# One gather in 56 of a graph kernel fetched row by row on two other queues

### Which function is being tuned?

```python
# layer 0
edge_input = concat([x[dst], x[src], edge_attr, u_edge], axis=1)
edge_messages = relu(edge_input @ W1.T + b1)
aggregated = segment_sum(edge_messages, dst, num_segments=6250)
y = relu(concat([x, aggregated, u_expanded], axis=1) @ W2.T + b2)
x = layernorm(x + y)
# layer 1
h = relu(concat([x[src], x[dst], edge_attr], axis=-1) @ msg_w1 + msg_b1)
messages = h @ msg_w2 + msg_b2
aggregated = segment_sum(messages, dst) / max(counts, 1)
updated = relu(concat([x, aggregated], axis=-1) @ upd_w1 + upd_b1) @ upd_w2 + upd_b2
x = layernorm(x + updated)
```

### What was edited?

In each layer, for groups 22, 36, 50, ... 386 (one in 14, 27 in all) the fourth of the four gathers is left out. Its 128 rows come in 128 DMAs of one row each, into a tile `Qx` of two halves: 56 on SyncE's queue, four per group, and 72 on ScalarE's, six per group, beginning eight groups ahead. Each reads its index from `ixr` into a register. VectorE adds such a group in two pieces, 384 columns from the ring and 128 from `Qx`. The ring has 11 groups instead of 12, and so 9 are gathered ahead instead of 10. The last group's gathers are cut to its 320 valid edges: three gathers, the third of 64 rows. Eleven `trial` gathers of other sizes and tables are placed behind the gathers ahead of the edge blocks, eight in layer 0 and three in layer 1, into slots of the ring that are not yet in use, and GpSimd waits for them to land.

```diff
-R_EA, R_PB, R_BC, R_Q, R_ST, R_S, R_M, R_PT = 2, 4, 2, 12, 3, 6, 3, 4
+R_EA, R_PB, R_BC, R_Q, R_ST, R_S, R_M, R_PT = 2, 4, 2, 11, 3, 6, 3, 4
...
+HP, HO = 14, 22
+ROWS_SP, ROWS_ACT = 4, 6
+NH = len(range(HO, NG - 1, HP))
+SPLIT = HP * ROWS_SP
+SIZES = (16, 64, 96, 112, 120, 124, 126, 127)
...
+        def by_rows(g):
+            return g >= HO and (g - HO) % HP == 0 and (g - HO) // HP < NH
+
+        def tiles(g):
+            return -(-VALID // P) if g == NG - 1 else J - by_rows(g)
...
+        def row_loads(e, l, engine, s, g, n, lo, hi):
+            h, r = g // HP, g % HP
+            p0, p1 = lo + r * n, min(lo + (r + 1) * n, hi)
+            if h >= NH or p0 >= p1:
+                return
+            if r == 0:
+                e.wait_ge(es[l]["ix"], 16 * (h + 1))
+                if h >= 2:
+                    e.wait_ge(es[l]["tt"], (h - 2) * HP + HO + 1)
+            _, rows_at = nc.values_load_multi_w_load_instructions(
+                ixr[0:1, h % 2, p0:p1], engines=[engine], min_val=0, max_val=N - 1,
+                skip_runtime_bounds_check_because="an index of a node, which the gathers use as it is")
+            for p, at in zip(range(p0, p1), rows_at):
+                e.dma_start(Qx[p:p + 1, h % 2, :], tabQ[l][bass.ds(at, 1), :]).then_inc(s[h % 2], 16)
+
+        def trial(e, k, rows, table):
+            w = table.shape[1]
+            at = (PF * J + k) * D
+            to = Qr[0:rows, at:at + w] if table.dtype == F32 else Qr[0:rows, at:at + w // 2].bitcast(BF16)
+            e.indirect_dma_start(to, None, table, bass.IndirectOffsetOnAxis(ap=srcE[0:rows, 0, 0:1], axis=0)).then_inc(s_trial, 16)
+
         def gathers(e, l, g0, g1):
             for g in range(g0, g1):
                 if g >= R_Q:
                     e.wait_ge(es[l]["tt"], g - R_Q + 1)
-                for j in range(J):
-                    e.indirect_dma_start(Q[:, g % R_Q, j, :], None, tabQ[l][:, :],
-                                         bass.IndirectOffsetOnAxis(ap=srcE[:, g, j:j + 1], axis=0)).then_inc(es[l]["q"][g % R_Q], 16)
+                for j in range(tiles(g)):
+                    p = VP if g == NG - 1 and j == VJ else P
+                    e.indirect_dma_start(Q[0:p, g % R_Q, j, :], None, tabQ[l][:, :],
+                                         bass.IndirectOffsetOnAxis(ap=srcE[0:p, g, j:j + 1], axis=0)).then_inc(es[l]["q"][g % R_Q], 16)
...
                 gathers(e, 0, 0, PF)
+                for k, rows in enumerate(SIZES):
+                    trial(e, k, rows, tabQ[0][:, :])
+                e.wait_ge(s_trial, 16 * len(SIZES))
... (SyncE, per group)
-                            base = e.value_load(baseI[0:1, g:g + 1], min_val=0, max_val=N - 1)
+                            _, (base,) = nc.values_load_multi_w_load_instructions(
+                                baseI[0:1, g:g + 1], engines=[mybir.EngineType.SP], min_val=0, max_val=N - 1,
+                                skip_runtime_bounds_check_because="an edge's destination, which is a node")
                             e.dma_start(PB[0:K, g % R_PB, :], tabP[l][bass.ds(base, W), :].rearrange("w (h d) -> (w h) d", d=D)).then_inc(v_pb[g % R_PB], 16)
+                            row_loads(e, l, mybir.EngineType.SP, v["rS"], g, ROWS_SP, 0, SPLIT)
... (ScalarE, per group)
                         for g in range(NG):
+                            row_loads(e, l, mybir.EngineType.Activation, v["rA"], g, ROWS_ACT, SPLIT, P)
                             e.wait_ge(v_tt, g + 1)
... (VectorE, per group)
-                                e.tensor_tensor(M[:, g % R_M, :, :].rearrange("p j d -> p (j d)"), bank[g % R_C][:, :],
-                                                Q[:, g % R_Q, :, :].rearrange("p j d -> p (j d)"), ALU.add).then_inc(v_tt, 1)
+                                n = (J - by_rows(g)) * D
+                                m = M[:, g % R_M, :, :].rearrange("p j d -> p (j d)")
+                                last = e.tensor_tensor(m[:, 0:n], bank[g % R_C][:, 0:n], Qr[:, g % R_Q * J * D:g % R_Q * J * D + n], ALU.add)
+                                if by_rows(g):
+                                    h = (g - HO) // HP
+                                    e.wait_ge(v["rS"][h % 2], 16 * SPLIT * (h // 2 + 1))
+                                    e.wait_ge(v["rA"][h % 2], 16 * (P - SPLIT) * (h // 2 + 1))
+                                    last = e.tensor_tensor(m[:, n:], bank[g % R_C][:, n:], Qx[:, h % 2, :], ALU.add)
+                                last.then_inc(v_tt, 1)
... (between the layers)
                     gathers(e, 1, 0, PF)
+                    trial(e, 0, P, tabQ[1].rearrange("n (a d) -> (n a) d", a=4))
+                    trial(e, 1, P, tabQ[1].rearrange("n (a d) -> (n a) d", a=2))
+                    trial(e, 2, P, tabP[0][:, :])
+                    e.wait_ge(s_trial, 16 * len(SIZES) + 48)
```

More of the change, by code:

```diff
@@ L41 @@
 NBIG = 11904
+HP, HO = 14, 22
[3 more added lines that the diff above has]
+SIZES = (16, 64, 96, 112, 120, 124, 126, 127)
+VALID = E - (NG - 1) * GE
+VJ, VP = VALID // P, VALID % P
 WALL = ("wq0", "wp0", "wc0", "wu0", "w2x", "w2a", "w2u", "wq1", "wp1", "wc1", "mwT", "uwx", "uwa", "uw2")
@@ L83, in build @@
         Q = Qr[:, :].rearrange("p (r j d) -> p r j d", r=R_Q, j=J)
+        Qx = sb("Qx", [P, 2, D])
+        ixr = sb("ixr", [1, 2, P], I32)
         X = sb("X", [P, NB, D])
@@ L130, in build @@
             v.update((n, sem(f"{n}{l}")) for n in ("C", "st", "s", "cn", "tt", "rl", "A", "ag"))
-            v.update((n, sem(f"{n}{l}")) for n in ("gg", "gsc"))
+            v.update((n, sem(f"{n}{l}")) for n in ("gg", "gsc", "ix"))
+            v.update((n, sems(f"{n}{l}_", 2)) for n in ("rS", "rA"))
             es.append(v)
@@ L136, in build @@
                "C": v["C"], "d": v["st"], "dT": v["s"], "h": v["tt"], "G": v["rl"], "Gs": v["A"], "done": v["ag"]} for v in es]
+        s_trial = sem("s_trial")
         s_tabQ = [sems(f"s_tabQ{l}_", R_PT) for l in range(2)]
@@ L199, in pieces_sync, with q_count @@
                 e.dma_start(node_rows(tabP[l], c), P3[:, c % R_PT, 0:n, :]).then_inc(s_tabP[l][c % R_PT], 16)
+        def by_rows(g):
+            return g >= HO and (g - HO) % HP == 0 and (g - HO) // HP < NH
+        def tiles(g):
+            return -(-VALID // P) if g == NG - 1 else J - by_rows(g)
+        def q_count(g):
+            return 16 * sum(tiles(i) for i in range(g % R_Q, g + 1, R_Q))
+        def row_loads(e, l, engine, s, g, n, lo, hi):
[17 more added lines that the diff above has]
+            e.indirect_dma_start(to, None, table, bass.IndirectOffsetOnAxis(ap=srcE[0:rows, 0, 0:1], axis=0)).then_inc(s_trial, 16)
         def gathers(e, l, g0, g1):
@@ L217, in build @@
         RQB = 4
-        VALID = E - (NG - 1) * GE
-        VJ, VP = VALID // P, VALID % P
         def x_load(e, i):
@@ L522, in _ @@
                     with e.If(ok):
+                        e.dma_start(ixr[0:1, 0, :], a["srcH"][0:1, :]).then_inc(v["ix"], 16)
                         for g in range(NG):
@@ L536, in _ @@
                                 e.wait_ge(v_C, g - R_PB + 1)
-                            base = e.value_load(baseI[0:1, g:g + 1], min_val=0, max_val=N - 1)
+                            _, (base,) = nc.values_load_multi_w_load_instructions(
+                                baseI[0:1, g:g + 1], engines=[mybir.EngineType.SP], min_val=0, max_val=N - 1,
+                                skip_runtime_bounds_check_because="an edge's destination, which is a node")
                             e.dma_start(PB[0:K, g % R_PB, :], tabP[l][bass.ds(base, W), :].rearrange("w (h d) -> (w h) d", d=D)).then_inc(v_pb[g % R_PB], 16)
+                            row_loads(e, l, mybir.EngineType.SP, v["rS"], g, ROWS_SP, 0, SPLIT)
+                            h = g // HP + 1
+                            if g % HP == HP // 2 and h < NH:
+                                if h >= 2:
+                                    e.wait_ge(v_rl, (h - 1) * HP)
+                                e.dma_start(ixr[0:1, h % 2, :], a["srcH"][h:h + 1, :]).then_inc(v["ix"], 16)
                     with e.Else():
@@ L583, in _ @@
                                 e.wait_ge(v_C, g + 1)
-                                e.wait_ge(v_q[g % R_Q], 64 * (g // R_Q + 1))
+                                e.wait_ge(v_q[g % R_Q], q_count(g))
                                 if g >= R_M:
                                     e.wait_ge(v_A, g - R_M + 1)
-                                e.tensor_tensor(M[:, g % R_M, :, :].rearrange("p j d -> p (j d)"), bank[g % R_C][:, :],
-                                                Q[:, g % R_Q, :, :].rearrange("p j d -> p (j d)"), ALU.add).then_inc(v_tt, 1)
+                                n = (J - by_rows(g)) * D
[7 more added lines that the diff above has]
+                                last.then_inc(v_tt, 1)
                             if l == 1 and i % 16 == 15 and i // 16 < NC:
@@ L895, in laid_out @@
```

(1 more changed line is left out.)

### What did one profiled run look like?

How to read it: one execution, slowest core, us unless ns; L and a number is a source line. 1 busy time by engine, 2 the same in 40 slices (tenths; PEclk the granted TensorE clock), 3 DMA queues, 4 the chain that set the end, 5 groups by cost and what they waited for, 6 DMA issues and landing times. The chain is left out here.

```text
span 4140.8 us, 53825 instructions
## 1 busy us (share of the span) xinstructions
PE 3377.1 (82%) x16906; PEld 3172.6 (77%) x16906; DVE 1671.7 (40%) x3965; ACT 591.0 (14%) x1005; POOL 2977.3 (72%) x3156
## 2 busy tenths in 40 slices
PE   6998888888888888788779878878787787887886
PEld 4997787777878778787759877777777787777773
DVE  4544444444444444444445343434333333333333
ACT  1111111111111111111321111111111111111113
POOL 4777777777777777777267777777777777777771
PEclk6555555555555555555755555555555555555556
DMA  6554444444444444444155444444444444444431
GB/s 224 162 163 135 140 130 142 146 133 140 131 140 143 139 140 130 140 139 141 50 160 172 141 140 140 130 140 130 141 143 137 140 131 140 140 142 140 131 118 33
DMA packets 286577, 569.11 MB, mean 137 GB/s; under 512 B 165416, under 2 KB 197523, under 8 KB 248976
## 3 DMA queue, kind: packets, MB, share of 16 engines
q1 hardware_dynamic: 185326, 357.82, 25.9%
q0 software_dynamic: 100096, 205.20, 19.1%
q10 hardware_dynamic: 866, 2.56, 0.2%
HBM read 545.86 MB, written 19.45 MB: 137 GB/s over the span
## 5 line engine op out<-in xcount | busy, mean ns | idle before, releaser
L206 POOL DMA_INDIRECT Qr<-tabQ,srcE x3128 | 2956.5, 945 | 1078.4 <-issue 969.9
L615 PE MATMUL bank<-wall,BIG 128*128 128x128 f32 x6256 | 1596.3, 436 | 36.1 <-DMA BIG<-in_eaT 36.1
L628 PE MATMUL bank<-BIG 128*128 128x42 f32 x6256 | 1458.9, 413 | 13.1 <-ACT BIG L557 13.1
L615 PEld LDWEIGHTS bank<-wall,BIG 128*128 128x128 f32 x6256 | 1419.4, 331 | 36.5 <-DMA BIG<-in_eaT 36.5
L628 PEld LDWEIGHTS bank<-BIG 128*128 128x128 f32 x6256 | 1419.7, 331 | 13.7 <-ACT BIG L557 13.7
L587 DVE TENSOR_TENSOR BIG<-bank,Qr 128x512 f32<-128x512 f32 x782 | 540.0, 690 | 2094.3 <-issue 1772.2
L619 PE MATMUL bank<-BIG 126*128 126x128 bf16 x3128 | 484.0, 310 | 650.5 <-DVE BIG L570 648.4
L557 ACT ACTIVATE BIG<-BIG 128x512 f32<-128x512 f32 x782 | 492.4, 630 | 3363.2 <-DVE BIG L587 3363.2
L619 PEld LDWEIGHTS bank<-BIG 126*128 126x128 bf16 x3128 | 341.9, 141 | 773.9 <-DVE BIG L570 746.0
L570 DVE TENSOR_TENSOR BIG<-bank,BIG 126x512 bf16<-126x512 f32 x782 | 534.5, 684 | 38.4 <-DMA BIG<-in_dstR 38.1
L576 DVE TENSOR_TENSOR BIG<-bank,relE 128x168 f32<-128x168 f32 x782 | 252.2, 323 | 0.0
(11 more groups left out here) (94 smaller groups left out, 486.2 us busy)
## 6 DMA issues: line engine op xcount, KB each, us to landing
BIG<-in_eaT SPq DMA_DIRECT2D x196, 1024.0 KB, 5.6
BIG<-in_dstR SPq DMA_DIRECT2D x96, 1008.0 KB
Qr<-tabQ,srcE POOLq DMA_INDIRECT x3128
BIG<-tabP SPq DMA_DIRECT2D x782, 31.5 KB
tabP<-BIG SPq DMA_DIRECT2D x24, 384.0 KB, 2.8
tabQ<-BIG SPq DMA_DIRECT2D x24, 256.0 KB, 3.5
X<-in_xN SPq DMA_DIRECT2D x1, 3136.0 KB, 12.0
out<-BIG SPq DMA_DIRECT2D x12, 256.0 KB, 2.3
```

Of the source, the lines that this page charges most:

```text
L206: e.indirect_dma_start(Q[:, g % R_Q, j, :], None, tabQ[l][:, :], bass.IndirectOffsetOnAxis(ap=srcE[:, g, j:j + 1], axis=0)).then_inc(es[l] ...
L615: e.matmul(bank[i % R_C][:, j * D:(j + 1) * D], ea[:, k % R_EA, (i % LQ * J + j) * P:(i % LQ * J + j + 1) * P], wc[l], start=(j == 0), sto ...
L628: last = e.matmul(bank[4 + g % 2][:, 0:W], M[:, g % R_M, j, :], S[:, g % R_S, j, :], start=(j == 0), stop=(j == J - 1))
```

### How long did it take before?

| | |
|---|---|
| time, median of 3 runs | 4140.62 us (4137.34 to 4142.07) |
| time of the profiled execution | 4142.51 us |
| its span in the profile | 4140.8 us |
| PE (TensorE) busy | 3377.1 us, 82% |
| POOL (GpSimd) busy | 2977.3 us, 72% |
| DVE (VectorE) busy | 1671.7 us, 40% |
| ACT (ScalarE) busy | 591.0 us, 14% |
| POOL DMA_INDIRECT (L206) | x3128, 945 ns each, idle before them 1078.4 us |
| mean granted clock of TensorE | 0.518 of full speed |

### What did the forecast say?

GpSimd's gathers were taken to set the pace of both edge stages. From 4140.6 us, minus 60 for 48 gathers, plus 2 for waiting on the trial gathers, it predicted 4083 us, range 4072 to 4118.

### What happened to the run time?

The edit saved 1.4% of the run time.

The changed kernel took 4080.28 us (median of 6 runs, 4078.36 to 4082.33) beside 4140.39 us for the kernel before on the same chip: 0.9856 of its time, 95% interval 0.9843 to 0.9869, or 60.1 us less. The prediction was 4083 us.

The account below looks back on a forecast made before the run.

Parts of the forecast that it names:

- 60.0 forecast: GpSimd's stream in both edge stages: net 24 gathers fewer per layer, 48 in all, at 1.250 us each, 60.0 us saved.
- Row loads are free: ScalarE's queue: six row loads at 0.5 us plus the 0.63 us relu make 3.6 us, inside a 4.91 us group.
- The rival, a row load dear enough to make ScalarE the bound: ScalarE: 0.8 us per row load makes 5.4 us a group, about 4400 us total; slower by over 0.2% given 0.12.
- The shorter head start: Before the edge stages: prefetching 9 groups instead of 10 puts 4 gathers per layer back behind the barrier.
- The trial gathers hide: Before both edge stages: trial gathers vanish in idle gaps of 15.71 and 8.22 us, but for perhaps 2 us waiting.
- TensorE has room: Edge stages: TensorE's sums by destination repeated after 4.31 us, while GpSimd's gathers cost about 4.99 us a group.

### Why was the prediction right?

**The main cause.** GpSimd's stream of gathers sets the time of both edge stages, and the change takes 24 gathers per layer, net, off its path, at 1.250 us each: 60 us, measured 60.1. A gather costs GpSimd the same as before (946 ns busy, 945 before) and there are 56 fewer. With the 54 gathers put back and the row loads still made, the kernel took 4144.93 us; without these gathers and without the row loads, so with old data in their place, 4078.17 us on the same chip. The 66.8 us between them, over 54 gathers, are 1.24 us each. The first of the two kernels also makes the row loads; set against the kernel with the row loads but without the trial gathers (4079.78 us, same chip) the difference is 65.2 us, 1.21 us each. From 600 to 1900 us GpSimd issues the same number of gathers before and after, 1042 and 1041, while TensorE gets through 5564 matmuls for 5482.

That 60.0 forecast meets 60.1 measured so closely is partly luck. The two streams became 29.9 and 29.0 us shorter, 58.9 together; 1.2 us came from the stretches between and behind them, which the sum did not have, and the 2 us that it added for the trial gathers came out as about 1.

**Row loads are free here.** The forecast said that six loads and the relu fit on ScalarE, at 0.5 us a load 3.6 us in all. The timeline of the changed kernel, with the lines of ACT (ScalarE):

```profile
1020.75 0.63 ACT L611 ACTIVATE BIG<-BIG 128x512 f32<-128x512 f32 x1 [8.13 <-DVE BIG L643]
1021.90 2.40 ACTq L235 DMA_DIRECT2D Qx<-tabQ  x6
1024.35 0.63 ACT L611 ACTIVATE BIG<-BIG 128x512 f32<-128x512 f32 x1 [2.97 <-issue]
1026.10 2.40 ACTq L235 DMA_DIRECT2D Qx<-tabQ  x6
1028.54 0.63 ACT L611 ACTIVATE BIG<-BIG 128x512 f32<-128x512 f32 x1 [3.57 <-issue]
```

Six loads issue in 2.40 us, 0.40 us each. In front of them stand 0.52 us (1021.38 to 1021.90) or 1.12 us (1024.98 to 1026.10) between the relu's end and the first load, the time that reading the indexes adds. From relu to relu that makes 3.6 to 4.2 us of the 4.9 us of a group, so the forecast's 3.6 us hold at the low end. The test that counts is the kernel without any row load: 0.9856 of the kernel before, the same as with them. On one chip it took 4078.17 us, and the kernel with row loads and without trial gathers 4079.78 us. The added piece of VectorE's addition took 0.28 us, as forecast (below 0.3). The Trainium skill's page "DMA: Bandwidth & Descriptors", under "Issuing engines are not separate DMA queues", says that issuing from several engines saves only the time that a sequencer takes to initiate a DMA. It adds that this time is usually small beside the DMA. Here only that time was saved, as the page says, but it was not small: the DMA share from 600 to 1900 us is 0.46 before and 0.47 after, and what moved is issue work, from GpSimd's 1.250 us a gather, which sets the pace, to two queues that had room.

**The rival, a row load dear enough to make ScalarE the bound.** The forecast gave 4400 us for 0.8 us a load. The loads cost half of that to issue, 0.40 us, and 0.49 to 0.59 us with their share of the time in front of them, so it did not come about. Its test was also too strict in form. It asked that each group fit into 4.91 us. With 12 loads in a group ScalarE took 6.08 us a group, six groups in a row, and the kernel took 4077.0 us, no more than with six. The ring of gathered groups carries such a delay as long as the groups behind it can catch up before GpSimd runs out of slots: TensorE can do a group in 4.02 us, so eight short groups made up for the six long ones. At 0.8 us a load ScalarE would have held the kernel up even so, for 12 groups in 14 make row loads: 12 x 5.43 + 2 x 4.02 = 73.2 us where GpSimd needs 55 x 1.250 = 68.7 us, 54 times, about 240 us more, an estimate. Where ScalarE's load would begin to cost is not shown by any run.

**The shorter head start: right size, wrong reason.** The forecast said that gathering nine groups ahead instead of ten puts four gathers back behind the barrier, 5 us a layer. Those 5 us are real, since GpSimd's wait for VectorE's first addition ended at 106.8 us with group 11 next, where it had ended at 106.55 us with group 12 next. But they come from the ring of 11 slots: in the changed kernel without the trial gathers, ten groups ahead instead of nine gave 4078.67 us instead of 4079.78. GpSimd only waited longer for the first free slot (7.40 us instead of 2.75). And the kernel with the 54 gathers put back, in the ring of 11, took 7.1 us more than the kernel before on the same chip, where four gathers a layer for the ring, less one that the last group gives back, make 6 x 1.250 = 7.5. Had the change kept the ring at 12, with room for `Qx` found elsewhere, 8 x 1.250 = 10 us more should be had, an estimate; that was not tried.

**The trial gathers hide, as forecast, but for about 1 us.** Without them the kernel took 4079.78 us, 0.9861 of the kernel before, where the changed kernel has 0.9856 on another chip: no difference that can be measured. In front of layer 1's edge block VectorE's memset of 5.39 us ends last, not GpSimd. In front of layer 0's the edge gathers start at 94.44 us with the trials and at 93.45 without. The forecast put 2 us down to waiting for the last trial to land. What the timelines show instead is a copy of VectorE that took 1.71 us beside the last trial gather and 0.41 us without; the cause of that stays open.

**TensorE has room: right, by more than forecast.** It was read from one interval of 4.31 us between groups. That interval was one of the short ones in an uneven stream, so that it pointed the right way was in part luck. With one gather less in every group from group 22 on, and without row loads, the kernel took 3414.57 us, with TensorE 96% busy at 4.02 us a group in the first layer. So it was the number of gathers that held the kernel at 4.9 to 5.0 us a group.

### What carries over to other kernels?

Where one engine issues back to back and the rest wait, price the change in its instructions: the count taken off its stream times its pitch (busy plus gap, here 0.944 + 0.30 us) gave the gain to within 1 us in 60. Work moved to other engines' queues need not fit every step: here six steps of 6.08 us in 14 cost nothing at a mean of 4.91, with a ring of 11 between and an engine behind it that could catch up. How far a producer can run ahead is set by the ring's depth at the moment the first slot comes free, so gathering more ahead buys nothing once the ring fills anyway.

### What did the runs show of the hardware?

A gather's cost on GpSimd hardly depended on its rows. The first trial gather, of 16 rows, kept GpSimd busy for 0.87 us and the fourth, of 112 rows, for 0.93 us, against 0.94 us for 128 rows in the stream. Each size ran once in a kernel. The four trials behind these, of 120 to 127 rows, took 0.98, 1.31, 0.98 and 2.57 us, but a gather of 128 rows just ahead of the trials took 1.62 us too, so the number of rows does not explain it. Nor did the size of a row matter: the trial gather of 128 rows of 128 bytes in layer 1 took 0.94 us, as those of 512 bytes do. Cutting a gather from 128 rows to 16 saved 0.07 us; only leaving it out pays.

A load of one row of 512 bytes at a run-time address mostly took 0.40 us to issue on ScalarE's queue, twelve in a row as well as six (4.76 us for 12), and 0.38 us on SyncE's (1.51 us for 4).

The granted clock of TensorE was 0.50, the lower of its levels (1.2 GHz), with TensorE busy for 83% of the time (the changed kernel, 600 to 1900 us) and for nearly 100% of it (the kernel with three gathers in a group, 1800 to 3300 us). The windows view of the latter:

```profile
1800.00:3300.00 1500.00, 1497.25 (x7594) 1473.44 (x7594) 706.20 (x1561) 239.11 (x380) 1075.92 (x1140) 0.50 0.51 158
```

The first busy time is TensorE's, 1497 of 1500 us, and the number before the DMA share of 0.51 is the granted clock.
